# First FFN layer in four 256-token tiles, and attention for each own query block by itself

### What is the reference?

```python
x = x + _L0_attn_a_ref(_layernorm(x), ...)   # x: (4, 1024, 128)
x = x + _L0_ffn_ref(_layernorm(x), Wg, Wu, Wd)
x = x + _L0_attn_b_ref(_layernorm(x), w_in, w_out)
x = x + _L0_ffn_ref(_layernorm(x), Wg, Wu, Wd)

# _L0_ffn_ref: 8 experts, hidden 128, FFN 512, summed over all experts
h = silu(x @ wg) * (x @ wu);  acc = acc + h @ wd
# _L0_attn_b_ref: 16 heads of 8, ALiBi bias, causal
scores = einsum('bhqd,bhkd->bhqk', q, k) * scale + alibi_bias
ctx = einsum('bhqk,bhkd->bhqd', softmax(scores), v);  return ctx @ w_out
```

### What does the change do?

The first layer has four tiles of 256 tokens, 16 steps each, with two chunks of 128 channels a step, as the second layer has; the number of steps stays 96. An attention unit is one own block and four heads (16 units for 8). Block `slot` is projected, regrouped and attended during tile `slot + 1`, beside FFN steps. Of block 3 all but the first 12 maxima items of 32 comes after step 79, with its scores. In the steps, maxima go as pairs of items on two row groups, into two PSUM banks (A and T), and score items one at a time, twice a step; scores and values have 128 query columns a matmul for 256. From the first scores to step 79 silu is made from tanh, with one more VectorE operation a step. GpSimd makes the low parts from step 20, before from 32.

```diff
-FFN_TILES = 2 * TILES
-PIECES = NT // NQ
-RUNS = ((0, FIRST_STEP[TILES + 1]), (FIRST_STEP[TILES + 1], STEPS))
+FFN_TILES = QUARTER_TILES + OWN_TILES
+PIECES = NT // FN
+TILE_STEPS = CH // PIECES
+MIDDLE = (FFN_TILES - 1) * TILE_STEPS
+RUNS = ((0, MIDDLE), (MIDDLE, STEPS))
...
-FIRST_POOL_LOW = CH
+FIRST_POOL_LOW, ONES_AT = 20, 12
...
-ALONE = 6
+MIX_M = 12
+MIX_S = 0
...
-def score_items(u):
+def score_items(slot):
     items = []
-    both = extent(u * SPT)
-    for j in range(both):
-        items += [(e, [(hp, j, 0, NQ) for hp in range(2)]) for e in range(2)]
-    late = range(both, extent(u * SPT + 1))
-    items += [(e, [(hp, j, P, P) for j in late for hp in range(2)]) for e in range(2)]
+    for jj in range(0, extent(slot), 2):
+        items += [(e, [(hp, j) for j in (jj, jj + 1) for hp in range(2)]) for e in range(2)]
     return items
...
+    def attend(slot, m_at, free):
+        todo, per, first_n, last = [], extent(slot), slot * NG, slot + 1 == SLOTS
+        m0, s0, at = M_TO[first_n] - per, S_TO[first_n] - per, m_at
+        for g in range(NG):
+            n = first_n + g
+            for i in range(m0 + g * per, m0 + (g + 1) * per, 2):
+                todo.append((at, 1, "maxima", (i, i + 1)))
+                split, at = at + 1, at + (M_GAP[slot] if i < M_ALONE else ALONE_GAP)
+            todo += [(split, 2, "split", n), (split + MT_LATER, 2, "mT", n)]
+            first = max(split + SCORES_LATER, free)
+            if not last:
+                first += (1 - first) % PER
+            for i in range(s0 + g * per, s0 + (g + 1) * per, 2):
+                if last:
+                    todo += [(first, 3, "scores", (i, i + 1)), (first + 1, 0, "values", i // 2)]
+                    done, first = first + 1, first + ALONE_GAP
+                else:
+                    todo += [(first, 3, "scores", (i,)), (first + 1, 3, "scores", (i + 1,)),
+                             (first + 3, 0, "values", i // 2)]
+                    done, first = first + 3, first + S_GAP[slot]
...
+PROJ_AT = ((2, "yout"), (4, "yT"), (4, "stats"), (7, "norm"), (9, "xT"), (10, "k"), (13, "q"),
+           (15, "rest"), (15, "second"), (17, "v"))
+MAXIMA_AT, M_GAP, S_GAP, ALONE_GAP = (27, 27, 27, 30), (6, 3, 3, 3), (3, 3, 3, 2), 2
+MT_LATER, SCORES_LATER = 4, 10
...
-TANH = range(BESIDE_EXP[0] + 2, BESIDE_EXP[-1] + 3)
+TANH = range(BESIDE_EXP[0] + 2, MIDDLE)
...
-        xn_hi = sb("xn_hi", [P, 2, NT], F32R)
+        xn_hi = sb("xn_hi", [P, 2 + OWN_TILES, FN], F32R)
...
-            return bank(A_BANK if i < M_ALONE else M_BANKS[i % len(M_BANKS)])
+            return bank((A_BANK, T_BANK)[i % 2] if i < M_ALONE else M_BANKS[i % len(M_BANKS)])
...
-                for w, at, tok in pieces(k):
-                    pe.matmul(dst[:, at], w_hi[m][:, w], x_hi[:, tok], start=True, stop=False)
+                for w, at in pieces(k):
+                    pe.matmul(dst[:, at], w_hi[m][:, w], x_hi, start=True, stop=False)
...
-                        mm = pe.matmul(s_bank(it)[:, at:at + nq], k_all[r:r + K2, g * 2 + hp, j * P:(j + 1) * P],
-                                       q_all[r:r + K2, g * 2 + hp, first:first + nq], start=True, stop=not masked)
+                        mm = pe.matmul(s_bank(it)[:, at], k_all[r:r + K2, g * 2 + hp, j * P:(j + 1) * P],
+                                       q_all[r:r + K2, g * 2 + hp, mine], start=True, stop=not masked)
```

More of the change, by code:

```diff
@@ L33 @@
 OWN = SLOTS * P
-SPT = SLOTS // TILES
-NQ = SPT * P
+FB = 2
+FN = FB * P
+QUARTER_TILES = S // FN
+OWN_TILES = OWN // FN
+SPT = SLOTS // OWN_TILES
 EPS = 1e-5
@@ L47 @@
 NG = HEADS // HG
-UNITS = TILES * NG
+UNITS = SLOTS * NG
 PARTS = 3
@@ L59 @@
 HALF = P // 2
-MCOLS = HG * SPT
+MCOLS = HG
 MROWS = PARTS * MCOLS
@@ L98, with max_items @@
 M_BANKS, S_BANKS = (0, 1, 2), (S_BANK, Y_BANK, A_BANK)
-ALONE = 6
+MIX_M = 12
+MIX_S = 0
 def extent(slot):
     return HALVES * (slot + 1)
-def max_items(u):
+def max_items(slot):
     items = []
[L113 to L119, removed]
+    whole, rest = divmod(extent(slot), SUB)
+    for kc in range(whole):
+        for hp in range(2):
+            items += [(e, [(hp, kc * SUB, SUB)], kc) for e in range(2)]
+    if rest:
+        items += [(e, [(hp, whole * SUB, rest) for hp in range(2)], whole) for e in range(2)]
     return items
-def score_items(u):
+def score_items(slot):
     items = []
-    both = extent(u * SPT)
-    for j in range(both):
-        items += [(e, [(hp, j, 0, NQ) for hp in range(2)]) for e in range(2)]
-    late = range(both, extent(u * SPT + 1))
-    items += [(e, [(hp, j, P, P) for j in late for hp in range(2)]) for e in range(2)]
+    for jj in range(0, extent(slot), 2):
+        items += [(e, [(hp, j) for j in (jj, jj + 1) for hp in range(2)]) for e in range(2)]
     return items
@@ L158, in schedule @@
             put(PER * k, 0, "left", (name, c))
[L159 to L202, removed]
@@ L203, in schedule @@
-    todo += [(at, 4, "warm", ("in turn", WARM_EACH)) for at in range(WARM_TO)]
-    between[1] += [("table", ACT.Exp), ("yout", 2), ("yT", 2)] + [(name, i) for _, _, name, i in sorted(todo)]
+    for t in range(1, QUARTER_TILES):
+        for p, name in PREP_AT[t]:
+            put(PER * TILE_STEPS * (t - 1) + p, 0, name, t)
+    def attend(slot, m_at, free):
[18 more added lines that the diff above has]
+                    done, first = first + 3, first + S_GAP[slot]
+            free = first
+            if n + 1 < UNITS:
+                todo += [(done + 1, 4, "o_out", n), (done + 2, 5, "oT", n)]
+        todo += [(done + 2 + later, 6, name, i) for later, (name, i) in zip(CHAIN_AT, CHAIN[slot])] if not last else []
+        return sorted(todo, key=lambda e: e[:2]), free
@@ new lines, in schedule @@
+    free = 0
+    for slot in range(SLOTS):
+        base = PER * TILE_STEPS * (slot + 1)
+        for p, name in PROJ_AT:
+            put(base + p, 0, name, slot)
+        todo, free = attend(slot, base + MAXIMA_AT[slot], free)
+        if slot + 1 < SLOTS:
+            for p, _, name, i in todo:
+                put(p, 0, name, i)
+    between[1] += [("yout", QUARTER_TILES), ("yT", QUARTER_TILES)]
+    for p, _, name, i in todo:
+        if p < end[0] and (name != "maxima" or i[0] < M_ALONE) and name not in ("scores", "values"):
+            put(p, 0, name, i)
+        else:
+            between[1].append((name, i))
@@ L206, in schedule @@
     between[1] += [("table", ACT.Silu), ("o_out", UNITS - 1), ("oT", UNITS - 1)]
-    for name, i in CHAIN[1]:
+    for name, i in CHAIN[slot]:
         if name in WARM_CHAIN:
@@ L316, in build @@
             xo = sb("xo", [P, OWN], F32, two)
[L317 to L325, removed]
+            k_part = sb("k_part", [P, PARTS, FN], BF16, two)
+            q_part = sb("q_part", [P, PARTS, P], BF16, two)
+            k_rest = sb("k_rest", [P, FN], F32, two)
+            q_rest = sb("q_rest", [P, P], F32, two)
+            q_even = sb("q_even", [P, P], F32, two)
+            q_own = sb("q_own", [P, P], F32, two)
+            ntok2 = sb("ntok2", [P, FN], F32, two)
+            xp_hi = sb("xp_hi", [P, FN], F32R, two)
+            xp_lo = sb("xp_lo", [P, FN], F32R, two)
             ctxt = sb("ctxt", [P, SLOTS, D], F32, two)
-            ctxT = sb("ctxT", [P, NQ], F32, two)
-            oS = sb("oS", [P, NQ], F32, two)
+            ctxT = sb("ctxT", [P, P], F32, two)
+            oS = sb("oS", [P, P], F32, two)
             pr = sb("pr", [P, PR, NT], F32, two)
@@ L361, in xs, with own_blk, x_prep, prep @@
             return x[:, blk * P:(blk + n) * P]
+        def own_blk(slot, n=1):
+            return xo[:, slot * P:(slot + n) * P]
         def x_tile(t):
-            return xs(t * SUB, SUB) if t < TILES else xo[:, (t - TILES) * NQ:(t - TILES + 1) * NQ]
-        def blocks(t):
-            return SUB if t < TILES else SPT
+            return xs(t * FB, FB) if t < QUARTER_TILES else own_blk((t - QUARTER_TILES) * SPT, SPT)
+        def x_prep(i):
+            return xs(i * FB, FB) if i < QUARTER_TILES else own_blk(i - QUARTER_TILES)
+        def prep(i):
+            t, first, n = PREPS[i]
+            return xn_buf(t), slice(first * P, (first + n) * P), n
+        def xn_buf(t):
+            return t % 2 if t < QUARTER_TILES else 2 + t - QUARTER_TILES
         def gate_bank(k):
@@ L381, in s_bank @@
                 return bank((M_BANKS + S_BANKS)[(i - S_LAST) % (len(M_BANKS) + len(S_BANKS))])
-            return bank(S_BANK if i < S_EARLY else S_BANKS[i % len(S_BANKS)])
+            return bank(S_BANK if i < S_ALONE else S_BANKS[i % len(S_BANKS)])
         def tile(k):
-            return max(t for t in range(FFN_TILES) if FIRST_STEP[t] <= k)
+            return k // TILE_STEPS
         def pieces(k):
[L390 to L393, removed]
+            c = k % TILE_STEPS * PIECES
+            return [(slice((c + i) * P, (c + i + 1) * P), slice(i * FN, (i + 1) * FN)) for i in range(PIECES)]
         def col(r):
@@ L769, in down @@
                 t, at = tile(k), k % H_BUFS
```

(137 more changed lines are left out.)

213 lines of the change are left out of this document (101 added, 112 removed).

### What did one profiled run look like?

The page is one execution under the profiler, slowest core; times in us unless marked ns, Lnnn a source line. Parts: engine busy times, 40 slices in busy tenths (PEclk is TensorE's granted clock), DMA queues, the critical chain, the costliest instruction groups (busy, mean ns, idle before and its releaser), DMA issues.

```text
span 461.4 us, 6280 instructions; the slowest of 8 cores (456.4 to 461.4 us)
## 1 busy us (share of the span) xinstructions
PE 412.9 (89%) x2403; PEld 286.8 (62%) x2403; DVE 215.7 (47%) x425; ACT 205.0 (44%) x362; POOL 143.4 (31%) x159
## 2 busy tenths in 40 slices
PE   6858989999999799799999999989598988788995
PEld 6425666678888678444445557879573333347995
DVE  3485477457555733255532235443248765003231
ACT  2363455635444434214334545535240455662552
POOL 4177637001000516322212225627330000003554
PEclk9988888888888868779999999979889999999999
DMA  7970000022000005600000000003700000000000
GB/s 228 325 205 1 0 2 1 0 34 28 0 1 0 0 1 133 72 1 1 3 2 2 0 1 0 1 1 104 102 0 3 1 2 3 15 1 1 0 1 11
DMA packets 16440, 14.88 MB, mean 32 GB/s; under 512 B 1414, under 2 KB 13926, under 8 KB 16358
## 3 DMA queue, kind: packets, MB, share of 16 engines
q1 hardware_dynamic: 15980, 14.03, 12.9%
q10 hardware_dynamic: 432, 0.47, 0.5%
HBM read 11.82 MB, written 2.67 MB: 31 GB/s over the span
## 4 chain that ended last, share of the span: by engine, by line
PE 67%; DVE 11%; DMA 8%; ACT 5%; POOL 4%; issue 3%; SPq 2%; POOLq 0%; DVEq 0%
PE ps L744 8%; PE ps L746 8%; PE ps L745 8%; PE ps L895 5%; PE ps L780 5%; PE ps L848 4%; DMA k_all<-kd 4%; PE ps L782 4%; PE ps L781 4%; PE ps L925 4%; PE ps L901 4%; PE ps L633 3%; PE ps L856 3%; PE ps L637 2%; PE ps L695 2%
## 5 line engine op out<-in xcount | busy, mean ns | idle before, releaser
L620 POOL TENSOR_TENSOR h_lo<-hid,h_hi 128x512 fp32r<-128x512 f32 x64 | 82.1, 1284 | 179.5 <-ACT h_hi L1108 179.3
L1102 ACT ACTIVATE sg<-ps 128x512 f32<-128x512 f32 x87 | 52.1, 598 | 118.8 <-PE ps L746 118.7
L744 PE MATMUL ps<-xn_hi,w_hi 128*128 128x512 f32 (+1 forms) x256 | 97.8, 382 | 1.9 <-DVE xn_lo L1228 0.9
L745 PE MATMUL ps<-xn_lo,w_hi 128*128 128x512 f32 (+1 forms) x256 | 92.0, 359 | 0.0
L746 PE MATMUL ps<-xn_hi,w_lo 128*128 128x512 f32 (+1 forms) x256 | 91.8, 359 | 0.0
L1362 DVE TENSOR_TENSOR hid<-sg,ps 128x512 f32<-128x512 f32 x87 | 59.5, 684 | 61.8 <-PE ps L746 61.0
L1173 ACT ACTIVATE pr<-ps 128x512 f32<-128x512 f32 x80 | 44.7, 596 | 49.1 <-PE ps L901 35.7
L1108 ACT CAST h_hi<-hid 128x512 fp32r<-128x512 f32 x96 | 58.8, 613 | 6.2 <-DVE hid L1362 6.1
L744 PEld LDWEIGHTS ps<-xn_hi,w_hi 128*128 128x128 f32 x256 | 53.0, 207 | 11.9 <-issue 2.4
L746 PEld LDWEIGHTS ps<-xn_hi,w_lo 128*128 128x128 f32 x256 | 52.7, 206 | 5.8
L745 PEld LDWEIGHTS ps<-xn_lo,w_hi 128*128 128x128 f32 x256 | 52.8, 206 | 5.2 <-issue 1.1
(11 more groups left out here) (160 smaller groups left out, 471.9 us busy)
## 6 DMA issues: line engine op xcount, KB each, us to landing
w_raw<-in_Wg SPq DMA_DIRECT2D x4, 512.0 KB, 9.7
w_raw<-in_Wu SPq DMA_DIRECT2D x4, 512.0 KB, 8.7
w_raw<-in_Wd SPq DMA_DIRECT2D x4, 512.0 KB, 11.3
k_all<-kd SPq DMA_DIRECT2D x4, 384.0 KB, 7.9
kd<-k_part SPq DMA_DIRECT2D x4, 256.0 KB, 2.5
q_all<-qd SPq DMA_DIRECT2D x4, 192.0 KB, 5.5
x<-in_hidden SPq DMA_DIRECT2D x2, 256.0 KB, 5.1
rinv<-in_rinv SPq DMA_DIRECT2D x1, 512.0 KB, 7.8
```

The lines of the kernel that those rows point to most:

```text
L620: g.tensor_tensor(h_lo[:, k % H_BUFS, :], hid[:, k % 4, :], h_hi[:, k % H_BUFS, :].bitcast(F32), ALU.subtract).then_inc(f["hlo"], 1)
L744: pe.matmul(dst[:, at], w_hi[m][:, w], x_hi[:, tok], start=True, stop=False)
L745: pe.matmul(dst[:, at], w_hi[m][:, w], x_lo[:, tok], start=False, stop=False)
L1102: a.activation(sg[:, k % 2, :], gate_bank(k), ACT.Silu).then_inc(f["gated"], 1)
```

### How long did it take before?

| | |
|---|---|
| time, two runs | 464.47 and 476.43 us, median 470.45 |
| the profiled execution: its own time | 464.19 us |
| its span on the slowest core | 461.4 us |
| TensorE matmul busy | 412.9 us (89%), 2403 instructions |
| TensorE weight load busy | 286.8 us (62%) |
| VectorE, ScalarE, GpSimd busy | 215.7, 205.0, 143.4 us (47%, 44%, 31%) |
| chain that ended last | PE 67%, DVE 11%, DMA 8%, ACT 5% |
| granted TensorE clock, mean of each core | 0.898 to 0.912 |

### Faster or slower?

Run time went up by 8.1%.

The changed kernel takes 502.99 us (500.24 to 505.37, 11 runs) where the kernel before took 466.16 us beside it (10 runs). The ratio is 1.0806, 95% interval 1.0770 to 1.0842: 8% slower, some 37 us. The profiled execution took 503.26 us, its span is 501.5 us on the slowest core, core 4, against 461.4 us.

A forecast was written before the change was run, and what follows sets the result against it. TensorE, 89% busy, was taken to bound the kernel. The terms -38 + 33 + 12 - 5 - 8 gave -6 us, taken as -9: from 464 us to 455 us, range 436 to 474.

The forecast's parts named there:

- The stretch alone: About 340 to 420 us, attention of own blocks 2 and 3 without FFN work: 80 us to become about 42.
- Attention was to cost about 88 us in the steps: Mixed steps: scores and masks 46 us, values 14, maxima 18, transposes and splits 10; about 88 where it cost about 50.
- the credit for pairing: Mixed steps: pairing the maxima saves some 5 us of the about 38 us that the dearer attention gives back.
- the price of the scores: Mixed steps: 48 unpaired items at 0.64 us and 96 masks at 0.16 us, together 46 us.
- The split into 256 columns: First layer's matmuls: up to 0.4 us a step at full clock, nothing below it; 12 us over some 40 steps.
- The sum: Whole kernel: -38 + 33 + 12 - 5 - 8 = -6 us, taken as -9 because some waits of the alone stretch go too.
- Two credits, 5 us of waits and 8 us of clock: First layer: waits for keys and the like lie under FFN steps, 5 us; 20 steps at clock 1.00, not 0.81, 8 us.
- The way named for the other side: Steps: unpaired scores and two-bank maxima make TensorE wait each step on ACT and DVE; about 478 us, slower 0.22.

### Why was the prediction wrong?

The main cause of the outcome: work moved out of the stretch in which attention ran alone was paid in full in the FFN steps, which TensorE bounds (42 us more over steps 16 to 79), while the stretch it left behind kept its 81 us, because each pair's values now waited 1.17 us for their own exps and TensorE, left sparse, ran there at a granted clock of 0.50. With the values put after the next pair's scores and nothing else altered, that stretch took 50.7 us and the kernel 475.2 us for 503.0, against 463 us of the kernel before; with block 2's attention also back in the stretch, 458.5 us. "Start to start" below means that a matmul is charged the time to the next one's start, less the waits.

- **The stretch alone was to fall from 80 to 42 us. This step failed, and it is the largest miss.** It took 81.3 us for 82.9. The estimate took the kernel before's cycle of about 1.5 us per pair and scaled it by the number of pairs. That cycle had the next pair's scores under the exps of this one. The diff places the values at `first + 1`, ahead of the next scores at `first + 2`, and each engine goes through its list in order, so the two exps (1.08 us) stood bare in each cycle: 18.7 us of waits. The cycle became 3.2 us with maxima in it, for 1.5. With the order mended the stretch measured 50.7 us, 9 above the estimate.
- **The clock in that stretch was taken as it had been and not asked about.** It was 0.50 from about 385 to 457 us on core 4, and for 65 to 72 us on each of the eight cores, where the kernel before had 0.96 to 1.00 over the stretch. A kernel of the same serial order with two dense fillers in each wait had 0.92 to 1.00 from 400 us on and took 488.5 us. The Trainium skill, in "TensorE: Matmul & The Clock Gate", section "What's actually happening", says that the slow state is the default and that activity releases it. The trace agrees: granted 0.50 is the 1.2 GHz level, and it came with TensorE's repeated waits and went with them.
- **Attention was to cost about 88 us in the steps for 50 before.** Charged from start to start without waits, scores, values, maxima, transposes and projection of the context took 76 us for 47: the growth of 29 us for 38, or for 33 after the credit for pairing, is nearly what was predicted. In detail the price of the scores was wrong: an unmasked single item took 0.32 us, not 0.64, while a masked one took 1.28 us, as forecast. That makes 37 us of scores for the 46 forecast.
- **The split into 256 columns was to cost 12 us.** The sum took 207 ns for a 512-column matmul at full clock, scaled from 256 ns at 0.81, against 254 ns for two of 256 columns. At full clock the 512-column ones started 0.23 us apart (235.98 and 236.21 us in the kernel before) and the 256-column ones 0.12 us, so nearly nothing is lost: with gate and up alone split, the kernel took 2 us more (ratio 1.0034). FFN matmuls did take 10.6 us more in steps 16 to 79, so the size came out near, by luck. Most of that is the mixing, which the sum left out. At full clock an FFN matmul of 256 columns next to attention had 0.21 us to the next start, one among its own 0.12, and there were 112 such places on each side for 55 in the kernel before: some 8 us, an estimate from the spacings of both kernels. With block 2's attention out of the steps, the same FFN matmuls in the same pieces took 157.4 us for 167.0 on core 3.
- **Two credits, 5 us of waits and 8 us of clock, hardly came.** TensorE's waits in steps 16 to 79 were 17.3 us for 13.9. Those for the keys, before the first maxima of a block, were 6.3 us for 6.9: the first of them, 3.7 us at 143 us, stands in the profile without a cause but ended as the keys landed. Those for the normalised tokens fell from 5.9 to 2.0 us, and the others together grew from 1 to 9 us. On core 4 the clock stood at 0.81 until about 209 us in both kernels, though attention had begun to mix in earlier. And full clock for 0.81 was worth less than the 0.4 us a step that the sum took: a 256-column FFN matmul took 0.119 us for 0.134, which is 0.27 us for the 18 of a step.
- **The way named for the other side, TensorE waiting at every step for VectorE and ScalarE, is not what happened.** Those waits grew by 3 us, and most of the growth is TensorE's own work. The slower end came from the stretch alone and from TensorE's own work in the steps.

The sum was -38 + 33 + 12 - 5 - 8 = -6 us, with a little more taken off. Measured on core 4 it is +1 for the first steps, +42 for steps 16 to 79 and -2 for the stretch. The mixed steps were 10 us worse than the sum, the stretch 36 us worse.

That attention in the steps was not hidden shows when block 2's attention and twelve maxima items of block 3 are taken out of them, beside the mended order: on core 3, steps 16 to 79 lost 49 us and the stretch gained 33, and the kernel took 458.5 us for 475.2. Of the 16 us some 10 are FFN matmuls, which stood next to attention less often (about 7 us) and ran less at clock 0.50 (about 3 us). Another 6 are scores, which go as pairs on two row groups when alone: 0.33 us for a pair of unmasked items, where two single ones take 0.64. The Trainium skill, "TensorE: Matmul & The Clock Gate", section "The mechanism" of its part on packing small matmuls, says that matmuls on different row groups overlap in the array, each starting about 4 ns behind the one before. The trace agrees: with the order mended, the first two matmuls of a pair of items started 4 ns apart (406.905 and 406.909 us), and the third 66 ns after the first.

### What carries over to other kernels?

Moving work beside a stage helps only where the engine that does the work has idle time in that stage; TensorE had next to none in the FFN steps, so 42 us were paid there for a stretch that lost 32 us even with its order mended. When a schedule is rewritten, look for the distance between a producer and its consumer on an in-order engine: one place too few put an exp latency into each of 16 cycles. And a stretch made sparser may lose its clock as well, so price a wait on TensorE at more than its own length. Small matmuls placed between large ones also cost something at each change, here about 0.1 us on either side of a piece.

### What did the runs show of the hardware that was not expected?

- In the changed kernel's stretch of attention alone TensorE waited 1.17 us before the values of each pair, every 2.8 to 3.2 us, with small matmuls (63 rows, or 9 columns of output) between the waits, and the granted clock stood at 0.50 for 65 to 72 us without a break on every core. No single wait there was over 1.4 us. With nearly all of those waits gone, and the same matmuls, the clock was 0.87 on average and 0.96 from 400 to 420 us.
- The price of a small matmul depended on its neighbour. In the mixed steps at full clock a 128-column bf16 matmul of 63 rows started 59 ns on average after another of its kind (55 to 68 ns). It was followed by an FFN matmul, of 128 rows, only after 146 ns, and by a mask matmul, also of 128 rows, after 159 ns; from the mask matmul back to one of 63 rows it was 162 ns, but from the mask matmul to the FFN, 128 rows both, 39 ns. So the masks, a third of the score matmuls, made an item cost four times as much (1.28 us for 0.32), and moving attention between FFN matmuls costs at every change.
- Fillers that kept the clock in the kernel before were worth nothing there: without 22 of them the clock fell to 0.57 from 330 to 350 us on one core, where VectorE was busy with maxima, and the time was the same (ratio 1.0009).
